# Four chunks of 512 tokens and one of 256, and a fifth weight buffer, in the expert layers

### What is the reference?

```python
def _L0_ffn_ref(x, gate_w, expert_w):      # 8 experts, H = 1024
    scores = jnp.einsum('bsh,eh->bse', x, gate_w)
    chosen = jnp.argmax(scores, axis=-1)
    onehot = jax.nn.one_hot(chosen, gate_w.shape[0], dtype=x.dtype)
    expert_out = jnp.einsum('bsh,efh->bsef', x, expert_w)
    return x + jnp.einsum('bsef,bse->bsf', expert_out, onehot)

x = L0_attn_x                              # (2, 8192, 1024)
x = x + 0.5 * _L0_ffn_ref(_layernorm(x, axis=-1), L0_ffn_gate_w, L0_ffn_expert_w)
x = x + _L0_attn_ref(_layernorm(x, axis=-1), L0_attn_Wqkv, L0_attn_Wout, L0_attn_bout)
x = x + 0.5 * _L0_ffn_ref(_layernorm(x, axis=-1), L0_ffn_gate_w, L0_ffn_expert_w)
```

### Which lines change?

The 2304 tokens are cut into 512, 512, 512, 512 and 256, where they were cut into 512, 512, 512, 384 and 384. The ring of weight buffers has five where it had four, each with a semaphore of its own for its loads and one for its write backs. Since a piece's buffer is no longer its number modulo four, the semaphore of its write back is remembered with it.

```diff
@@ tchunks
             out.append((t, w))
             t += w
-        if len(out) >= 2 and out[-1][1] < 512:
-            tot = out[-2][1] + out[-1][1]
-            w1 = tot // 2
-            out[-2] = (out[-2][0], w1)
-            out[-1] = (out[-2][0] + w1, tot - w1)
         return out
@@ emit_ffn
-            webuf = sb("webuf", [128, 4 * 2048], BF16)
+            webuf = sb("webuf", [128, 5 * 2048], BF16)
...
-            wsem = ["w0", "w1", "w2", "w3"]
-            tsem = ["tee0", "tee1", "tee2", "tee3"]
+            wsem = ["w0", "w1", "w2", "w3", "w4"]
+            tsem = ["tee0", "tee1", "tee2", "tee3", "tee4"]
             wload = [b.count[s] // 16 for s in wsem]
-            wfree = [0, 0, 0, 0]
-            wtee = [0, 0, 0, 0]
+            wfree = [0, 0, 0, 0, 0]
+            wtee = [0, 0, 0, 0, 0]
...
             piece_tee = [0] * 32
+            piece_tee_sem = [""] * 32
...
-                        buf = sidx % 4
+                        buf = sidx % 5
...
                             if ffn_idx == 0:
-                                b.wait("pool", tsem[piece % 4],
+                                b.wait("pool", piece_tee_sem[piece],
                                        piece_tee[piece])
...
                             piece_tee[e * 4 + h] = wtee[buf]
+                            piece_tee_sem[e * 4 + h] = tsem[buf]
```

More of the change, by code:

```diff
@@ L188, in build_program @@
               "w3", "tee0", "tee1", "tee2", "tee3", "mk0", "mk1", "dso",
-              "dx0", "dx1", "dx2", "dx3", "dx4", "dx5", "dx6", "dx7"):
+              "dx0", "dx1", "dx2", "dx3", "dx4", "dx5", "dx6", "dx7",
+              "w4", "tee4"):
         b.sem(s)
@@ L1009, in barrier @@
             for s in ("pe", "dve", "act", "pool", "dsp", "dpl",
-                      "w0", "w1", "w2", "w3",
-                      "tee0", "tee1", "tee2", "tee3"):
+                      "w0", "w1", "w2", "w3", "w4",
+                      "tee0", "tee1", "tee2", "tee3", "tee4"):
                 b.wait(e, s)
```

### Where does the old version spend its time?

How to read it: one execution, slowest core, us unless ns; L and a number is a source line. 1 busy time by engine, 2 the same in 40 slices (tenths; PEclk the granted TensorE clock), 3 DMA queues, 4 the chain that set the end, 5 groups by cost and what they waited for, 6 DMA issues and landing times.

```text
span 2558.0 us, 27905 instructions; the slowest of 8 cores (2530.7 to 2558.0 us)
## 1 busy us (share of the span) xinstructions
PE 2058.3 (80%) x9872; PEld 1034.7 (40%) x9872; DVE 871.8 (34%) x1704; ACT 448.1 (18%) x1059; POOL 405.4 (16%) x511
## 2 busy tenths in 40 slices
PE   3685768988988289968976996899595989899892
PEld 0662224443545143423432442434392434344451
DVE  2113113243432443345235424533303233333333
ACT  3200000000000115512740471165400000000000
POOL 0000112424424200000000000000000115152443
PEclk9557889999999595678567657956656999999896
DMA  7006996545554651002001100100002554445564
GB/s 187 1 0 125 188 200 166 161 134 155 165 175 155 138 132 40 1 33 98 8 33 53 53 1 33 66 1 10 24 1 58 154 149 151 138 146 169 165 195 167
DMA packets 78117, 257.60 MB, mean 101 GB/s; under 512 B 9232, under 2 KB 20496, under 8 KB 73888
## 3 DMA queue, kind: packets, MB, share of 16 engines
q0 software_dynamic: 57648, 203.28, 29.1%
q1 hardware_dynamic: 20336, 52.55, 6.7%
HBM read 249.27 MB, written 33.63 MB: 111 GB/s over the span
## 4 chain that ended last, share of the span: by engine, by line
PE 73%; DMA 10%; DVE 8%; issue 3%; POOL 2%; ACT 2%; SPq 0%; DVEq 0%; POOLq 0%; ACTq 0%
PE pdf L98 34%; PE pss L98 11%; PE pq L98 6%; PE pgf L98 5%; PE pspt L103 4%; PE pv L98 4%; DMA webuff<-wexpT 3%; PE pbf L98 3%; PE pso L98 2%; DMA wexp_bf<-webuff 2%; DMA webuff<-wexp_bf 2%; POOL uscrf L109 2%; DMA x_sb<-xT 1%; PE pba L98 1%; DVE xc_at L109 1%
## 5 line engine op out<-in xcount | busy, mean ns | idle before, releaser
L98 PE MATMUL pdf<-lmbuff,webuff 128*128 128x512 bf16 (+1 forms) x5120 | 1037.7, 366 | 136.2 <-DVE lmbuff L109 76.4
L98 PEld LDWEIGHTS pdf<-lmbuff,webuff 128*128 128x128 bf16 x5120 | 507.9, 100 | 665.7 <-issue 197.8
L109 DVE TENSOR_TENSOR lmbuff<-xcf,mkbuff 128x1024 bf16<-128x1024 bf16 (+1 forms) x320 | 223.5, 708 | 660.9 <-PE pdf L98 647.7
L155 POOL DMA_DIRECT2D webuff<-wexp_bf x288 | 154.6, 537 | 959.3 <-PE pdf L98 802.9
L130 ACT CAST ev8f<-pdf 128x1024 bf16<-128x1024 f32 (+1 forms) x20 | 17.6, 930 | 1403.4 <-PE pdf L98 1403.4
L116 DVE TENSOR_SCALAR pn_bf_at<-p_at,rc_at 128x384 bf16<-128x384 f32 x256 | 95.9, 417 | 239.9 <-PE pspt L103 233.4
L146 ACT ACTIVATE p_at<-pss,negc_at 128x384 f32<-128x384 f32 x256 | 147.8, 590 | 36.1 <-PE pss L98 35.6
L98 PE MATMUL pss<-biasq_sb,idb 128*128 128x384 bf16 x256 | 128.5, 502 | 15.4 <-DVE k_sb_at L109 15.4
L98 PE MATMUL pss<-k_sb_at,q_sb_at 64*128 64x384 bf16 x256 | 127.4, 498 | 0.0
L98 PE MATMUL pgf<-gwT_sb,x_sb 128*128 128x8 f32 x576 | 123.2, 361 | 0.0
L98 PEld LDWEIGHTS pgf<-gwT_sb,x_sb 128*128 128x128 f32 x576 | 123.0, 333 | 0.0
(11 more groups left out here) (120 smaller groups left out, 1570.1 us busy)
## 6 DMA issues: line engine op xcount, KB each, us to landing
webuff<-wexp_bf POOLq DMA_DIRECT2D x288, 512.0 KB, 4.9
webuff<-wexpT POOLq DMA_DIRECT2D x32, 512.0 KB, 12.6
wexp_bf<-webuff SPq DMA_DIRECT2D x32, 512.0 KB, 9.3
wbufA_at<-wqkv_bf POOLq DMA_DIRECT2D x6, 2048.0 KB, 8.6
wbufB_at<-wqkv_bf POOLq DMA_DIRECT2D x6, 2048.0 KB, 8.1
x_sb<-xT SPq DMA_DIRECT2D x8, 1152.0 KB, 22.2
outT<-x_sb SPq DMA_DIRECT2D x8, 1024.0 KB, 12.0
mkbuff<-onehot_sc SPq DMA_DIRECT2D x48, 128.0 KB, 5.6
```

The lines of the kernel that those rows point to most:

```text
L98: E.matmul(a, b, c, start=st, stop=sp, tile_position=tp),
L109: eng, lambda E, o=out, x=a0, y=a1, op=op: E.tensor_tensor(o, x, y, op),
L155: eng, lambda E, o=out, i=in_: E.dma_start(o, i), inc=sem, n=16)
```

### How long did it take before?

| what | before |
|---|---|
| time, median of 2 runs | 2567.15 us (2556.73 to 2577.57) |
| the profiled execution's own time | 2559.55 us |
| its span, slowest core | 2558.0 us |
| spans of the 8 cores | 2530.7 to 2558.0 us |
| matmuls of the expert layers (`pdf`) | 5120, 1037.7 us busy |
| weight piece from DRAM in bf16, issue to landing, median | 4.9 us |
| weight piece in float32, issue to landing, median | 12.6 us |
| write back of a piece, issue to landing, median | 9.3 us |

### Faster or slower?

New time over old: 0.9908, so faster.

The changed kernel takes 2535.86 us (median of 22 runs, 2529.05 to 2560.01); the kernel before, now timed in 21 runs, takes 2558.93 us. The ratio is 0.9908, with a 95% interval of 0.9887 to 0.993: about 23 us less. The profiled execution took 2536.8 us; its cores span 2511.3 to 2535.2 us. Runs in which one die ran at a lower clock than the other are left out of all ratios, but not of the medians.

What follows compares the result with a forecast made beforehand. PE was taken to set the expert layers' pace while weights arrive, the weight stream limiting the 256 chunk. Terms 2 x 13 - 2 x 6 - 17 - 3 = -6 us, a little more for the last boundary: 2557 us, range 2533 to 2581.

Steps and rivals of the forecast that it cites:

- 6 from its terms: Whole kernel: 2 x 13 for the 256 chunks, less 2 x 6 for tails, 17 and 3 for the fifth buffer: -6 us.
- 4 for the last boundary: Last chunk boundary: shorter operand work was to bring a little more than the -6 us sum, giving 2557 us.
- the charge of 13 us per layer for the 256 chunk: Last chunk, each expert layer: 68 us estimated, 13 more than PE needs; 57 us at best with the weight stream as limit.
- The tail: Behind each layer's last matmul: 256 instead of 384 columns, about 7 us less, of which some 6 should come.
- 17 us as the worth of the fifth buffer: Both layers: the fifth buffer takes most of the 20.3 us of waits for weight pieces, counted as 17 us.
- A full stream: First chunk of layer 0: DMA share already 1.05, so a fifth buffer brings at most 3 us.
- The forecast's rival: First chunk of layer 0: held by four buffers' turnaround, 170 us falls to about 136, time 2526 us; no separate chance.
- the stream's rate: 256 chunk: 1.77 us of all DMA engines per piece against one used every 1.70 us; 57 us at best.
- GpSimd's interruptions: 256 chunk, second half: GpSimd interrupts weight issues for the previous chunk's 512-wide updates; with the stream limit, 68 us estimated.

### Why was the prediction right in its direction and too small in its size?

The forecast was no change, 2557 us, with a range of 2533 to 2581 us; it took 2535.86. The measured time lies in the range, 3 us above its lower end, and the change is under 2%; the sum does not hold. It had 10 us of gain (6 from its terms and 4 for the last boundary between chunks), and 23 were measured. Of the 21 us between 2557 and 2535.86, 8 are the base: the forecast stood on 2567.15 us, the median of two runs, and 21 runs put the kernel before at 2558.93.

**The main cause is the fifth weight buffer.** With the fifth buffer alone the kernel took 2529.31 us, ratio 0.989 (0.9865 to 0.9915), all of the gain; with the new chunks alone it took 2570.27 us, ratio 1.0065 (1.0024 to 1.0107), slower. With four buffers PE waited 18.8 us for bf16 weight pieces in the chunks behind each layer's first one (mean of the cores, both layers); with five and the old chunks 3.5 us. GpSimd issues the loads between its blocks of the update: in the second layer's first 384 chunk of the kernel before, one such block lasted from 2382.96 to 2391.51 us, 8.55 us without an issue, and the longest wait of that chunk, 4.01 us, ended at 2396.29.

**The waits cost more than they last.** With the fifth buffer alone those chunks together fell from 819.9 to 800.0 us, 20 us, for 15.3 us of waits taken away. The forecast had counted the waits at their length. Windows of 2 us of the kernel before, in its second layer's first 384 chunk, behind the wait of 1.43 us that ended at 2371.32 and behind the wait of 4.01 us that ended at 2396.29 (length, busy us and instructions of PE, PEld, DVE, ACT, POOL, granted clock, DMA share, GB/s):

```profile
2371.00:2373.00 2.00, 1.68 (x11) 1.06 (x12) 0.00 (x0) 0.00 (x0) 1.86 (x2) 1.00 1.03 397
2373.00:2375.00 2.00, 2.00 (x14) 1.22 (x13) 0.81 (x1) 0.00 (x0) 1.82 (x2) 1.00 0.53 205
2396.00:2398.00 2.00, 1.71 (x6) 0.89 (x7) 0.00 (x0) 0.00 (x0) 1.71 (x3) 0.50 1.02 401
2398.00:2400.00 2.00, 2.00 (x8) 0.91 (x6) 0.00 (x0) 0.00 (x0) 1.06 (x1) 0.50 0.51 209
2402.00:2404.00 2.00, 2.00 (x13) 1.22 (x12) 0.24 (x1) 0.00 (x0) 0.59 (x1) 0.98 0.25 51
```

Behind the long wait the granted clock is 0.50, the lower of the two levels, and 6 to 8 matmuls start in 2 us; in the window from 2402 it is 0.98. The 128 matmuls behind it took 23.80 us, those behind the short wait 20.96: 2.8 us on top of the 4.01. The Trainium skill's page "TensorE: Matmul & The Clock Gate", section "HAM oscillation — how this bites in real kernels", says that waits for DMA drop PE back to the low clock when they are long enough and that the work behind them then pays again; the 0.50 behind the wait of 4.01 us agrees. Not every such wait costs that: on another core, in the same chunk, the 128 matmuls behind a wait of 4.02 us took 20.96 us at a granted clock of 1.00. In the mean of the cores the stretches behind the waits in the first 384 chunks ran some 3.7 us longer than at full pace, both layers together, which is most of the difference between 20 and 15.3.

**The step that failed is the charge of 13 us per layer for the 256 chunk.** The forecast took the 256 chunk at 68 us, 13 above its matmuls, because the weight stream would limit it and GpSimd would interrupt its loads. The size of the chunk came out: measured 69.3 and 68.3. That is luck in part: of the 13 to 14 us above its matmuls only 7.5 and 6.7 were waits for weights. But the 13 us were set against the two 384 chunks at their bare matmul time of 163 us, with their waits counted apart. On the eight cores they took 179.7 us in layer 0 and 180.1 in layer 1, of which about 6 were waits for weights; some 10 us per layer, matmuls at the lower clock at the start of each chunk (the second 384 chunk started 8 matmuls in the 2 us from 2426 at a granted clock of 0.50, and 14 in those from 2430 at 1.00) and behind waits among them, were paid already. The last two chunks after, 182.4 and 181.3 us, cost only 3.9 us more for both layers. The forecast's 26 less the 12.6 us of waits that lay in those chunks makes 13.4; that is some 9.5 us too much. The measured time of the old chunks should have stood against the estimate of the new ones.

**The tail was right.** The tail is the update of the last chunk behind its last matmul. Forecast some 6 us less per layer, measured 6.8. It goes by the last chunk's width: with the 256 chunk moved to the fourth place and a 512 chunk last, the tail was 28.9 us and the kernel as slow as before, 2562.74 us, ratio 1.0017 (1.0005 to 1.0029).

**The other terms.** The forecast took 17 us as the worth of the fifth buffer in the chunks behind the first, a sum of waits. Split by the measured waits, 12.6 of it belong to the old 384 chunks and 4.4 to the second and third chunks; there it brought 8.0 us, and they now run with hardly a wait for weights (0.1 us in all, mean of the cores, against 6.2). The 4 us for the last boundary had the wrong sign: the forecast expected shorter operand work, but the gap ahead of the last chunk holds the casts and the first update block of the chunk before it, which is now 512 wide (four operations of 0.69 us on VectorE where they were 0.56), and it grew from 5.5 and 5.2 us to 6.5 and 6.1.

| us for both layers | forecast | measured, mean of the cores |
|---|---|---|
| last two chunks, waits included | +13.4 | +3.9 |
| tails | -12 | -13.6 |
| second and third chunks | -4.4 | -8.0 |
| first chunk of layer 0 | -3 | -5.5 |
| gaps ahead of the last two chunks | -4 | +2.1 |
| the rest of the span | 0 | -2.8 |
| sum | -10 | -23.9 |

**In the first chunk of layer 0 the reason was nearly right, the size too small.** A full stream was forecast, at most 3 us of gain; 161.4 fell to 155.9 us, and to 157.6 with the fifth buffer alone. With four buffers the stream was not quite full: in the three windows of 20 us from 320 to 380 us the slowest core's DMA share was 0.93, 0.95 and 0.99 before, and 1.00, 1.03 and 1.03 after. The forecast's rival, a ring held by the time in which a buffer is filled, used and written back, asked for 136 us and fell. The trace shows why: with 5 instead of 4 loads in flight a piece takes 15.7 instead of 12.6 us to land, 5/4 of it. More in flight at the same rate is only a longer queue.

**Of the two reasons given for the 256 chunk one was right.** For its 68 us the forecast named the stream's rate and GpSimd's interruptions. GpSimd's timeline in the changed kernel, where an expert of the second layer's 256 chunk begins (start us, length, what):

```profile
2472.76 2.26 POOL L150 DMA_DIRECT2D webuff<-wexp_bf  x4
2475.04 1.28 POOL L104 TENSOR_TENSOR uscrf<-x_sb,mbf 128x512 f32<-128x512 f32 x1
2476.46 1.16 POOL L104 TENSOR_TENSOR uscrf<-uscrf,ev8f 128x512 f32<-128x512 f32 x1
2477.76 1.27 POOL L104 TENSOR_TENSOR uscrf<-uscrf,hrbf 128x512 f32<-128x512 f32 x1
2479.17 1.26 POOL L104 TENSOR_TENSOR x_sb<-x_sb,uscrf 128x512 f32<-128x512 f32 x1
2480.38 1.64 POOL L150 DMA_DIRECT2D webuff<-wexp_bf  x3
```

For 5.4 us, 2475.04 to 2480.43, no load is issued; PE uses a piece every 1.79 us there (64 matmuls in 7.15 us), so three buffers come free in that time, and PE stops for 2.00 us before 2486.40. With those update blocks on VectorE the 256 chunks took 62.7 and 60.5 us, PE ran 185 matmuls in 20 us, and the stream carried 303 GB/s at a DMA share of 0.91: it was not the limit. That share beside 185 matmuls, 11.6 pieces, is 1.57 us of all DMA engines per piece, where the forecast had worked out 1.77. Part of the remaining 6 to 8 us over the 55 us of matmuls is the start of the chunk at the lower clock: in the second layer of that run, on its slowest core, the granted clock was 0.50 from 2418 to 2422 us, and the first 352 matmuls of the chunk took 41.40 us where 185 in 20 us make 38.1. No run was made without that.

**Why the two parts of the change lean on each other.** With four buffers the 256 chunk took 76.4 and 75.6 us: by an estimate from the rows above, four pieces of 1.79 us last 7.2 us and five last 9.0, where one GpSimd block and the landing of a load behind it take 5.4 and 4.9 us, 10.3. The fifth buffer pays for most of what the new cut costs. Over the fifth buffer alone the cut brings 13.6 us in the tails and takes back 16.3 in the last two chunks and 2.1 in the gaps ahead of them; the two timed ratios, 0.9908 and 0.989, cannot be told apart.

### What carries over to other kernels?

Set the measured time of the old stage, not its arithmetic, against the estimate of the new one: here the last two old chunks held 17 us per layer beyond their matmuls, and a forecast that charges such losses to the new chunk makes the change look worse than it is. A ring of buffers has to last through the longest block of other work on the queue that refills it, plus one landing; a wait that it saves is worth more than its length when the engine's clock falls behind it. A smaller last chunk shortens the tail nearly in proportion, but where each chunk streams all weights it also shortens, in the same proportion, the work behind which a piece's load can hide.

### What did the runs show of the hardware?

GpSimd's blocks vary with what VectorE does beside them. In the kernel before, second layer, first 384 chunk, VectorE made the next chunk's operand from 2382.65 to 2387.47 us (a subtraction of two SBUF tensors, 128x3072); the timeline of both:

```profile
2382.65 4.82 DVE L109 TENSOR_TENSOR xcf<-x_sb,mbf 128x3072 bf16<-128x3072 f32 x1
2382.96 1.28 POOL L109 TENSOR_TENSOR uscrf<-x_sb,mbf 128x512 f32<-128x512 f32 x1
2384.39 4.09 POOL L109 TENSOR_TENSOR uscrf<-uscrf,ev8f 128x512 f32<-128x512 f32 x1
2388.62 1.40 POOL L109 TENSOR_TENSOR uscrf<-uscrf,hrbf 128x512 f32<-128x512 f32 x1
2390.17 1.39 POOL L109 TENSOR_TENSOR x_sb<-x_sb,uscrf 128x512 f32<-128x512 f32 x1
2391.51 2.16 POOL L155 DMA_DIRECT2D webuff<-wexp_bf  x4
...
2395.10 1.15 POOL L109 TENSOR_TENSOR uscrf<-uscrf,ev8f 128x512 f32<-128x512 f32 x1
```

The same addition (the third line) took 4.09 us beside it and 1.15 us an expert later; the four loads behind it went out at 2391.51, and PE's wait of 4.01 us, the longest of that chunk, ended at 2396.29. The Trainium skill's page "SBUF — State Buffer", section "Who interferes with whom", says that a VectorE instruction with two SBUF inputs contends with a GpSimd instruction that reads SBUF; 4.09 against 1.15 us agrees, and the end of the long one, 1.0 us behind VectorE's, fits a block rather than a share of a rate. VectorE waits too: with GpSimd's operation of 2382.96 beside it, which took its usual 1.28 us, its subtraction took 4.82 us, where a wider one (128x4096) at 2037.05 with no GpSimd operation of this kind beside it took 4.42. In the tail, where both engines update, VectorE's first operation on 128x384 took 0.56 us and the next, beside GpSimd's, 1.16:

```profile
2513.53 0.56 DVE L109 TENSOR_TENSOR uscrf<-x_sb,mbf 128x384 f32<-128x384 f32 x1 [0.17 <-DVE ev8f L133]
2513.63 1.31 POOL L109 TENSOR_TENSOR uscrf<-x_sb,mbf 128x384 f32<-128x384 f32 x1 [11.53 <-DVE ev8f L133]
2514.19 1.16 DVE L109 TENSOR_TENSOR uscrf<-uscrf,ev8f 128x384 f32<-128x384 f32 x1
```

The DMA traffic of a core, which stood at 156 GB/s before and 151 after in the window from 2000 to 2020 us, with PE at its pace in 512 columns, went up to 303 GB/s in the 256 chunk with GpSimd's update blocks on VectorE, with all eight cores in the same program.
